# A two-layer mixture-of-experts kernel: expert tiles of 128 rows for 256, and weights loaded three tiles ahead

## The edit

The tile size `TS` goes from 256 to 128 rows, so that a layer has 71 tiles (9,088 rows) instead of 39 (9,984 rows), and `C`, the blocks of 128 rows in a tile, from 2 to 1. What hangs on `TS` changes with it: the regions, the pad rows, the table's size, and the loops over `C`. There are five weight buffers for four, eight row buffers for five and eight result buffers for six; the weights are asked for three tiles ahead instead of two. Each tile still loads the whole weight set of its expert. The products keep their form but for the 128 moving columns of the first one.

```diff
-TS = 256
+TS = 128
 C = TS // P
 NT = 2 * NTOK // TS + E - 1
...
-NW, NX, NY = 4, 5, 6
+NW, NX, NY = 5, 8, 8
...
         w_cur = [piece(WW) for _ in range(NW)]
         xs = [piece(C * RW).rearrange("p (c w) -> p c w", c=C) for _ in range(NX)]
         xT = [piece(TS) for _ in range(2)]
-        y_ = [z[:, k // 2, 2 * (k % 2):2 * (k % 2) + 2, :] for k in range(4)]
-        y_ += [piece(TS).rearrange("p (c d) -> p c d", c=C) for _ in range(NY - 4)]
-        g_ = [yl[:, k, :, :, :].rearrange("p c t d -> p (c t d)").rearrange("p (f s) -> p f s", f=FT) for k in range(2)]
+        y_ = [z[:, k // T, k % T:k % T + 1, :] for k in range(NY)]
+        g_ = [yl[:, 0, k, :, :] for k in range(2)]
...
             def experts(layer):
                 ac.wait_ge(S["table"], at("table", layer, PER["table"]))
                 first = layer * NT
-                for k in range(2):
+                for k in range(NW - 2):
                     load_weights(first + k)
                 for n in range(first, first + NT):
-                    if n + 2 < first + NT:
-                        load_weights(n + 2)
+                    if n + NW - 2 < first + NT:
+                        load_weights(n + NW - 2)
                     gelus(n)
```

## What the kernel has to compute

```python
logits = x @ Wr.T + br
topk_vals, topk_idx = jax.lax.top_k(logits, TOP_K)          # TOP_K = 2, E = 8
topk_w = jax.nn.softmax(topk_vals, axis=-1)
out = jnp.zeros_like(x)
for e in range(E):
    cw = jnp.sum(topk_w * (topk_idx == e), axis=-1)
    y = gelu(x @ W1[e].T + b1[e]) @ W2[e].T + b2[e]          # 128 -> 512 -> 128, exact gelu
    out = out + cw[:, None] * y
z = layernorm(out + x)
```

## The kernel as it stood

| | before |
|---|---|
| time, median of 3 | 1117.28 us (1116.56 to 1117.69) |
| profiled execution | 1119.15 us, span 1117.4 us |
| busy share PE, DVE, ACT, POOL | 75%, 56%, 37%, 38% |
| DMA, mean over the span | 111 GB/s |
| the two stretches of expert tiles | about 189 to 340 us and 889 to 1038 us |

### Its profile

The page is one execution under the profiler, slowest core; times in us unless marked ns, Lnnn a source line. Parts: engine busy times, 40 slices in busy tenths (PEclk is TensorE's granted clock), DMA queues, the critical chain, the costliest instruction groups (busy, mean ns, idle before and its releaser), DMA issues. The chain is left out here.

```text
span 1117.4 us, 18768 instructions
## 1 busy us (share of the span) xinstructions
PE 838.9 (75%) x5854; PEld 651.4 (58%) x5854; DVE 624.9 (56%) x2318; ACT 410.0 (37%) x876; POOL 425.6 (38%) x424
## 2 busy tenths in 40 slices
PE   3756733999991698989898998989995199999100
PEld 2544522999990366656566565656663199999100
DVE  2678651343223578787878778786772334222463
ACT  2323201443440055545454555555553044444000
POOL 2567773784552101013040404030203257555343
PEclk9767755999995589999999999999998599999655
DMA  2301115676652412222313131303100467766231
GB/s 59 115 23 47 39 49 187 216 233 231 226 171 68 149 72 80 77 76 77 96 68 104 49 105 39 114 15 119 41 1 20 143 209 229 237 226 205 84 102 57
DMA packets 81010, 124.48 MB, mean 111 GB/s; under 512 B 13904, under 2 KB 51280, under 8 KB 80656
## 3 DMA queue, kind: packets, MB, share of 16 engines
q1 hardware_dynamic: 60592, 58.21, 16.6%
q10 hardware_dynamic: 11232, 46.17, 13.4%
q0 software_dynamic: 9088, 18.89, 4.7%
HBM read 87.00 MB, written 38.39 MB: 112 GB/s over the span
## 5 line engine op out<-in xcount | busy, mean ns | idle before, releaser
L610 ACT ACTIVATE arena<-bank 128x512 f32<-128x512 f32 (+1 forms) x392 | 199.9, 527 | 195.7 <-PE bank L1263 152.0
L976 DVE TENSOR_REDUCE hmax<-bank 128x1 f32<-128x512 f32 (+3 forms) x512 | 221.5, 484 | 88.1 <-PE bank L1248 82.4
L1244 PE MATMUL bank<-k_alone,q_stack 128*128 128x512 f32 (+3 forms) x512 | 177.1, 388 | 38.1 <-DVE hmax L976 27.0
L610 ACT ACTIVATE yl<-bank,arena 128x256 f32<-128x256 f32 x312 | 122.9, 474 | 160.6 <-PE bank L1199 160.6
L1259 PE MATMUL bank<-q_stack,k_alone 128*128 128x512 f32 (+3 forms) x512 | 169.3, 372 | 2.3 <-ACT arena L610 2.3
L350 POOL DMA_INDIRECT xg<-H,slot x128 | 125.0, 976 | 92.1 <-DVE slot L848 55.4
L1208 PEld LDWEIGHTS bank<-arena,yl 128*128 128x128 f32 x1248 | 151.3, 192 | 3.9
L1208 PE MATMUL bank<-arena,yl 128*128 128x128 f32 x1248 | 151.6, 275 | 0.0
L1199 PE MATMUL bank<-arena 128*128 128x256 f32 x624 | 151.3, 386 | 0.0
L359 POOL DMA_INDIRECT yg<-z,dest x104 | 99.8, 960 | 109.3 <-DVE dest L926 88.8
L1244 PEld LDWEIGHTS bank<-k_alone,q_stack 128*128 128x128 f32 x512 | 92.2, 201 | 58.8 <-DVE hmax L976 43.7
(11 more groups left out here) (168 smaller groups left out, 1085.1 us busy)
## 6 DMA issues: line engine op xcount, KB each, us to landing
arena<-in_experts ACTq DMA_DIRECT2D x78, 578.0 KB
arena<-xg SPq DMA_DIRECT2D x78, 132.0 KB
yl<-yg SPq DMA_DIRECT2D x32, 256.0 KB, 3.3
k_alone<-k_rows SPq DMA_DIRECT2D x128, 64.0 KB, 1.9
q_stack<-q_rows SPq DMA_DIRECT2D x128, 64.0 KB, 1.9
k_rows<-parts SPq DMA_DIRECT2D x24, 256.0 KB, 2.4
q_rows<-parts SPq DMA_DIRECT2D x24, 256.0 KB, 2.2
xg<-pads SPq DMA_DIRECT2D x16, 132.0 KB
```

What stands on the lines that cost most here:

```text
L610: return nc.scalar.activation(out_, in_, fn, **kw).then_inc(S[name], 1)
L976: nc.vector.tensor_reduce(hmax[:, p, j, qt:qt + 1], src[:, c:c + (qt + 1) * P], AX.X, ALU.max).then_inc(S["max_done"], 1)
L1244: nc.tensor.matmul(to[:, c0:c0 + (qt + 1) * P], q_stack[:, n % RK, qt * P:(qt + 1) * P], k_alone[:, n % RK, h % 4, 0:(qt + 1) * P], start= ...
```

## A guess before measuring

The prediction took the DMA engines, loaded with weights, as the bound: 2.45 us a tile, 71 tiles 174 us for 145.5, plus 28 a layer less about 1, two layers plus 55 us, giving 1172 us, range 1148 to 1212.

## Measured

Change in run time: +2.2%.

| | before | changed |
|---|---|---|
| time, median of 4 | 1117.49 us (1116.56 to 1119.22) | 1142.51 us (1139.15 to 1145.85) |
| ratio, 95% interval | | 1.0218 (1.0195 to 1.0241) |
| profiled execution | 1119.15 us, span 1117.4 | 1139.15 us, span 1137.3 |
| layer 0, first transpose to last second product | 186.1 to 334.9 us: 148.8 | 186.9 to 344.9 us: 158.0 |
| layer 1, the same | 890.1 to 1038.3 us: 148.2 | 900.9 to 1060.6 us: 159.7 |

The change costs 25 us, and both stretches of expert tiles have grown, by 9.2 and 11.5 us in the profiled executions. The attention stage between them took 555.2 and 556.0 us. (The changed kernel's profiled execution is the fastest of its four, so its span shows only 20 of the 25 us.)

A forecast was written before the change was run, and what follows sets the result against it.

The forecast's parts named there:

- The main cause: Expert tile loop: 71 weight loads of 592 KB for 39 make DMA, not TensorE, the limit; slower 0.86.
- TensorE's work per tile: Tile loop: with half the rows a tile costs TensorE about 1.87 us, 133 us for 71 tiles.
- the price of a tile in DMA time: Tile loop: load 1.92, rows 0.20, scatter 0.17 us, together 2.29; estimated 2.32 to 2.65, likely 2.45.
- the 0.16: Tile loop: allowance from 2.29 to 2.45 us a tile for halved row packets and queues never completely full.
- plus 27: Each layer's tile stage: 174 us for 145.5, plus 28, less about 1 for shorter pads, first and last tile.
- more buffers and a third load ahead smooth this demand but do not lower it: Weight loads of the tile loop: added buffers and the third load ahead even out DMA demand; no size given.
- The other side of the forecast: Tile loop: deeper queues deliver 725 KB in 1.87 us, TensorE stays the limit, about 1092 us; faster 0.12.
- The clock: Tile loop: TensorE, about 75% busy, may get a lower clock at times, widening the upper side; no separate size.

## Afterwards

### Why the direction was right and the size was wrong

The prediction was slower, 1172 us (1148 to 1212); the kernel took 1142.5 us, a loss of 25 us for a forecast of 55.

**The main cause, and right.** The weight loads make the changed kernel slower: they fill the DMA engines. The prediction said that TensorE would have less to do and that the weight loads, 71 for 39 a layer, would take over as the limit. Of the changed kernel's loop the DMA engines are 96 to 99% busy, at 328 to 338 GB/s for 230 before. With one weight load for two tiles and all else alike, the kernel took 1108.2 us: 34 us less than with a load for each, and 9 less than before the change. So it is the weight traffic that makes the change slower. With six of seventeen TensorE instructions of a tile left out, the pace in layer 0 stayed at 2.17 us a tile (2.13 with them). With the old tiles of 256 rows and nearly a second weight set loaded for each, the kernel took 1132.5 us for 1117.5, at the same number of tiles.

**Right: TensorE's work per tile.** The prediction forecast 1.87 us a tile and gave three lengths for it: half of the old second product (0.98), half of the first (0.95), one transpose (0.19). They add up to 2.11, since recorded lengths overlap: 1.87 is half of the old period of 3.73 us, and from start to start the old transposes, first product and second product took 0.22, 1.73 and 1.78 us. With half the loads the pace was 1.90 us a tile, with TensorE 99.8% busy. So halving the moving columns of the first product cost at most 0.03 us a tile.

**Wrong: the price of a tile in DMA time.** This is the step that failed. The prediction priced a weight load at 1.92 us of all sixteen engines, taken from a stretch where they were 71% busy, summed to 2.29 us a tile, and put 0.16 on top for smaller row packets and queues that never fill, 2.45 us in all. The changed kernel needed 2.09 us of engine time and took 2.13 us a tile in the steady part of layer 0, 2.22 in layer 1. The weight load was most of the error:

- The weight load measured 1.69 us, not 1.92 (1.71 when taken from the bytes moved, as 1.92 and the figures that follow are). The time that a load's packets took was lower where the engines were full: 1.92 us at a share of 0.71 before the change, 1.81 at the same share with half the loads, 1.84 at 0.83, 1.71 at 0.99, 1.63 at 1.00 (the last with a second load beside it). At the same share two kernels differ by 0.11, so the share is not all of it. In these runs the packet time at 71% was above the price under load, and so 71% busy meant more room than it seemed.
- Queues nearly filled, to 99% in layer 0 and 96% in layer 1, once three loads were ahead. The row packets, half as large, cost 0.23 us a tile for 0.20, and the unfilled part was 0.04 us a tile in layer 0 and about 0.1 in layer 1. So the 0.16 was right for layer 1, and twice too high for layer 0.

The gap of 0.23 to 0.32 us a tile between 2.45 and 2.13 to 2.22 is 16 to 23 us over 71 tiles; the layers came out at plus 9.2 and 11.5 us where plus 27 was forecast.

The Trainium skill, "DMA: Bandwidth & Descriptors", section "Specifications", puts a core's share of the HBM at about 358 GB/s. Here the loops ran at 328 to 338, and the run with the doubled weights at 363, loads and scatters together: the fullest loop stands 1% above that figure, the changed kernel's 6 to 8% below it. By the page's figure, as an estimate, 725 KB a tile (weights, rows and scatter) are 2.03 us, nearer to the measured 2.13 than the 2.45 of the sum from busy shares. The measured 363 GB/s shows that the figure was no ceiling for this traffic, and one core ran alone here, so no run shows what a shared HBM would give.

**True, but taken too lightly: "more buffers and a third load ahead smooth this demand but do not lower it".** The demand is not lower, but the smoothing is worth 81 us, three times the loss. With the tile size alone, and weights asked for two tiles ahead as before, the kernel took 1223.2 us, 2.74 us a tile and the engines at 83%. A load landed 4.6 us after its issue, and two tiles of 1.90 us, less the 0.8 us between a product's start and the issue, leave 3.0 us. In the old kernel two tiles were 7.5 us, which hid it. Five weight buffers and three loads ahead alone brought 1145.8 us; the eight row and eight result buffers added nothing that the measurement resolves.

**The other side of the forecast** was that TensorE stays the limit and the kernel ends at 1092 us. Its premise, that packets take less of the engines' time in deeper queues, held in part (1.71 for 1.92 us a weight load), but fell short of the 1.87 us a tile that it needed; why packets take less is open. With half the loads, TensorE was the limit, and the kernel ended at 1108.2 us, not 1092. The sum missed three things. The stage fills and drains a little longer: with half the loads and the disturbance named next removed, the first transpose began at 186.9 us and the last second product at 325.3 us, 138.4 us for 71 tiles of 1.89 us (134 us), 4 us where the old kernel had 3 (148.8 us for 39 tiles of 3.73). The pace was 1.89 to 1.90 us for 1.87, 1 to 2 us a layer. And in eight tiles of each layer GpSimd's addition of 512 columns held up VectorE: cutting it to 8 columns gave 1100.1 us, 8.1 less, the largest single part. In the changed kernel itself the same overlap is seen, but there the engines of the DMA stood at 0.97 and 0.95 in those tiles, and what it costs there was not measured alone.

**The clock.** The prediction feared a lower clock for a TensorE about 75% busy, and widened its upper side for it. In the steady stretches the granted clock stayed at 1.00, with TensorE 93 to 96% busy by the record. That fear took no part in the outcome.

**Open.** Why the packets' time falls as the engines fill is not shown by these runs, nor why the doubled weights ran at 363 GB/s and the small tiles at 328 to 338. With a quarter of the second product the kernel took 1130.7 us, 12 less, though the pace in the middle of layer 0 was unchanged. In layer 1 it went from 2.22 to 2.10 us a tile and the DMA share from 0.96 to 0.99: there the engines were not quite full, and TensorE's work still cost some time. By which wait it did was not tested.

### What to carry to other kernels

When a tile is made smaller, list what is paid per tile and not per row: here 592 KB of weights, which turned a loop limited by TensorE at 71% DMA share into one limited by the DMA engines. For the new pace take the engines' rate near saturation, not the busy time of packets at part load scaled up; and count the distance of a load in time, not in tiles, since two tiles ahead covered 7.5 us before and less than a landing of 4.6 us after. When a per-tile period falls from 3.7 to 2 us, look again at every side job that used to vanish in it.

### What the runs showed of the hardware

- VectorE's `tensor_tensor` with one column a partition, both inputs in SBUF, takes 0.16 us, and 1.90 us where a GpSimd `tensor_tensor` of 128x512 runs (itself 1.27 us, ending with it; VectorE's record begins 0.60 us ahead of it, while GpSimd still issues a scatter). VectorE's copies from PSUM next to it kept their 0.28 us. By the Trainium skill, "SBUF — State Buffer", section "Who interferes with whom", a VectorE instruction with two SBUF inputs contends with GpSimd's reads for a shared pair of ports under an exclusive lock; the trace agrees, with the 1.90 us, and with the return to 0.16 us and 8.1 us less in all when GpSimd's addition is cut to 0.21 us.
- A float32 product with 128 moving columns nearly keeps its price per column: eight instructions of 128 columns issued in 0.89 us (963.12 to 964.01 us in the changed kernel's timeline), where those of 256 columns took 1.73 us before (from 962.47 to 964.20 us).
- TensorE's granted clock, between 220 and 320 us, was 1.00 (2.4 GHz) in the kernel before, in the changed one, and in the one with the tile size alone, where TensorE stood waiting for weights in many tiles; it was 0.93, so for a part at 1.2 GHz, in the one with a quarter of the second product.
